# Gate-weight products placed among a transformer's first steps, and a weight pack loaded in two halves

**Profile.** The page is one execution under the profiler, slowest core; times in us unless marked ns, Lnnn a source line. Parts: engine busy times, 40 slices in busy tenths (PEclk is TensorE's granted clock), DMA queues, the critical chain, the costliest instruction groups (busy, mean ns, idle before and its releaser), DMA issues. The chain is left out here.

```text
span 889.4 us, 16595 instructions
## 1 busy us (share of the span) xinstructions
PE 778.8 (88%) x6298; PEld 562.8 (63%) x6298; DVE 515.6 (58%) x1623; ACT 362.3 (41%) x1001; POOL 209.0 (23%) x249
## 2 busy tenths in 40 slices
PE   4588987988989989889889889889789899999996
PEld 3346746757747756757657656666557796666664
DVE  1256576585685685675675675666563545444442
ACT  1314515515515425425325335334325245555553
POOL 2001322322222222213213124124122011222222
PEclk8588999998998999999989999989998989999999
DMA  9990000001000010000010000020037153223210
GB/s 370 340 289 1 1 2 2 2 12 35 1 12 1 1 45 2 2 12 2 1 45 2 1 12 2 1 83 2 1 134 293 83 168 42 39 44 47 46 25 1
DMA packets 23903, 49.01 MB, mean 55 GB/s; under 512 B 3676, under 2 KB 20352, under 8 KB 22288
## 3 DMA queue, kind: packets, MB, share of 16 engines
q1 hardware_dynamic: 17584, 41.23, 13.2%
q0 software_dynamic: 6096, 5.14, 4.0%
q10 hardware_dynamic: 144, 1.57, 0.5%
HBM read 31.97 MB, written 16.87 MB: 55 GB/s over the span
## 5 line engine op out<-in xcount | busy, mean ns | idle before, releaser
L488 PE MATMUL ps<-arena,xT 128*119 128x256 f32 (+3 forms) x240 | 73.8, 435 | 25.1 <-DVE xT L1219 16.1
L1553 PE MATMUL ps<-arena,xsT 128*128 x192 | 90.3, 592 | 0.0
L1050 POOL TENSOR_TENSOR rstd<-ve,roots 119x1 f32<-119x1 f32 (+1 forms) x60 | 34.8, 580 | 227.2 <-DVE ve L1138 227.0
L605 PE MATMUL ps<-arena,xT 128*119 128x512 f32 (+1 forms) x160 | 77.5, 610 | 0.0
L851 ACT ACTIVATE xT<-ps 128x238 f32<-128x238 f32 x70 | 25.9, 370 | 103.5 <-PE ps L472 103.2
L488 PEld LDWEIGHTS ps<-arena,xT 128*119 128x119 f32 (+1 forms) x240 | 41.0, 192 | 40.1 <-DVE xT L1219 20.2
L1690 POOL DMA_INDIRECT out_dram<-y,row_no x24 | 37.3, 1555 | 102.3 <-ACT y L1653 97.8
L888 ACT ACTIVATE area<-ps,mxh 119x119 f32<-119x119 f32 x160 | 43.2, 376 | 34.3 <-DVE mxh L1211 34.3
L1211 DVE TENSOR_REDUCE mxh<-ps 119x4 f32<-119x476 f32 (+1 forms) x80 | 45.5, 603 | 12.1 <-PE ps L559 11.8
L888 ACT ACTIVATE arena<-ps,mxh 119x119 f32<-119x119 f32 (+1 forms) x160 | 39.9, 351 | 27.6 <-DVE mxh L1211 27.6
L1553 PEld LDWEIGHTS ps<-arena,xsT 128*128 128x128 f32 x192 | 34.6, 190 | 24.2 <-issue 22.9
(11 more groups left out here) (321 smaller groups left out, 1753.2 us busy)
## 6 DMA issues: line engine op xcount, KB each, us to landing
arena<-in_experts SPq DMA_DIRECT2D x8, 1536.0 KB, 9.9
expert_rows<-blank_row SPq DMA_DIRECT2D x8, 1170.0 KB, 13.3
arena<-in_l SPq DMA_DIRECT2D x1, 3882.0 KB, 26.7
arena<-in_patches SPq DMA_DIRECT2D x10, 357.0 KB, 3.7
xs<-expert_rows SPq DMA_DIRECT2D x24, 130.0 KB, 2.1
arena<-in_l SPq DMA_DIRECT2D x1, 2789.0 KB, 12.1
arena<-in_l0f SPq DMA_DIRECT2D x1, 2700.0 KB, 18.0
arena<-in_experts ACTq DMA_DIRECT2D x1, 1536.0 KB, 7.6
```

What stands on the lines that cost most here:

```text
L488: last = mm(PS[u][:tk, bank, 0:n], xT[u][:, (at + c) * TOK:(at + c) * TOK + tk], w[:, c * n:(c + 1) * n], start=(c == 0), stop=(c == KC - 1))
L605: last = mm(PS[u][:tk, 1 + j % 3, :], xT[u][:, c * TOK:c * TOK + tk], C["w_exp0"][:, c * NE0 * E + j * 512:c * NE0 * E + (j + 1) * 512], s ...
L1050: G.tensor_tensor(rstd[u][:tk, :], ve[u][:tk, :], roots[:tk, 0:1], ALU.pow).then_inc(rstd_ready[half], 1)
L1553: last = mm(PS[u][:, 1 + p, :], xsT[u][:, c * 128:(c + 1) * 128], view(arena[:], e_at + (p * KC + c) * FF, [1, FF]), start=(c == 0), stop= ...
```

**Timings so far.**

- median of 3 runs: 891.84 us (889.46 to 892.65)
- the profiled execution's own time: 891.15 us
- its span: 889.4 us
- TensorE (PE) busy: 778.8 us, 88%
- VectorE (DVE) busy: 515.6 us, 58%
- ScalarE (ACT) busy: 362.3 us, 41%
- GpSimd (POOL) busy: 209.0 us, 23%
- granted TensorE clock, mean: 0.945
- pack `l0` (2789.0 KB), from issue to landing: 12.1 us
- `in_gk` and masks, from issue to landing: 6.2 and 5.9 us

**Computes.**

```python
h = _L0_tok_ref(x, L0_tok_W)
h = concatenate([cls_tok, h])
h = h + _L0_attn_ref(_layernorm(h), W_qkv, b_qkv, W_out, b_out)          # softmax attention
h = h + _L0_ffn_ref(_layernorm(h), in_proj_w, in_proj_b, ...)            # attention with rope, 8 linear experts
h = h + _L1_attn_ref(_layernorm(h), w_gate, w_q, w_k, ..., w_gk1, w_gk2) # gated linear attention, 4 memories
h = h + _L1_ffn_ref(_layernorm(h), Wr, Wg, Wu, Wd, Sg, Su, Sd)           # top-2 experts and a shared one
```

**Patch.** The gate products go from `once()` to `begin(0, 0)`, behind the token products, and ScalarE's three copies of them to the head of its program. The pack `l0` is loaded as two halves with a semaphore each (the first half is the first attention's, the second the other's), and the second group's patches are queued behind both. ScalarE's scaling of the two query biases moves behind its first copy. Each user of the second half waits for it.

```diff
+L0_SPLIT = sum(w for _, w in PACKS["l0"][:8])
...
     weave(b(0, 0, "begin_first"))
-    once()
     weave(f(0, 0, "front_first"), b(1, 0, "begin_first"))
...
-            for u in UU:
-                sp.dma_start(xp[u], xp_d[u]).then_inc(x_landed[u], 16)
+            sp.dma_start(xp[0], xp_d[0]).then_inc(x_landed[0], 16)
             sp.dma_start(pack["gk"][:LOW, :], packs_d["gk"][:LOW, :]).then_inc(landed["small"], 16)
             sp.dma_start(masks[:], masks_d).then_inc(landed["small"], 16)
-            sp.dma_start(pack["l0"], packs_d["l0"]).then_inc(landed["l0"], 16)
+            sp.dma_start(pack["l0"][:, 0:L0_SPLIT], packs_d["l0"][:, 0:L0_SPLIT]).then_inc(landed["l0"], 16)
+            sp.dma_start(pack["l0"][:, L0_SPLIT:], packs_d["l0"][:, L0_SPLIT:]).then_inc(landed["l0b"], 16)
+            sp.dma_start(xp[1], xp_d[1]).then_inc(x_landed[1], 16)
...
+            def fuse_gates():
+                pe.wait_ge(landed["small"], 32)
+                for n in range(GATES * KC):
+                    j, c = divmod(n, KC)
+                    last = mm(PS[1][:, n // 4, n % 4 * 128:(n % 4 + 1) * 128], C["wgk1T"][:LOW, j * E + c * 128:j * E + (c + 1) * 128],
+                              C["wgk2"][:LOW, j * 128:(j + 1) * 128], start=True, stop=True)
+                last.then_inc(fused, 1)
...
                 last.then_inc(tok_used[u], 1)
+                if (u, i) == (0, 0):
+                    fuse_gates()
                 yield
                 pe.wait_ge(norm["a"], nth(i, 0, 1, u))
                 turn(u, TOK, "a", chunks(xa[u], TOK))
...
             nc.scalar.preload_act_table_set("natural_log_exp_and_others")
-            act.wait_ge(landed["l0"], 16)
-            for k in (0, 1):
-                A(nbq[k][:], C[f"bqk{k}"][:, 0:KC], ACT.Copy, scale=-float(D0) ** -0.5).then_inc(bias_scaled, 1)
-            act.wait_ge(bias_scaled, 2)
+            act.wait_ge(fused, 1)
+            for b in range(2):
+                A(wgk[:, b * 512:(b + 1) * 512], PS[1][:, b, :], ACT.Copy)
+            A(wgk[:, 1024:GATES * KC * 128], PS[1][:, 2, 0:GATES * KC * 128 - 1024], ACT.Copy).then_inc(fuse_copied, 1)
...
+            def scale_biases():
+                act.wait_ge(landed["l0"], 16)
+                act.wait_ge(landed["l0b"], 16)
+                for k in (0, 1):
+                    A(nbq[k][:], C[f"bqk{k}"][:, 0:KC], ACT.Copy, scale=-float(D0) ** -0.5).then_inc(bias_scaled, 1)
+                act.wait_ge(bias_scaled, 2)
+
             def begin(u, i):
                 yield
                 copy_turn(u, "a", nth(i, 0, 1, u)).then_inc(turn_copied["a"], 1)
+                if (u, i) == (0, 0):
+                    scale_biases()
                 yield from copy_q(u, TOK, i, 0)
```

More of the change, by code:

```diff
@@ L238, in placed, with all_groups @@
         yield places[n]
-def all_groups(eng, name, begin, front, back, route, shared, once=lambda: None):
+def all_groups(eng, name, begin, front, back, route, shared):
     at = PLACES[name]
@@ L390, in tower_kernel @@
         bias_scaled = sem("bias_scaled")
+        landed["l0b"] = sem("landed_l0b")
         by_step, q_spread, fused, fuse_copied = (sem(n) for n in ("by_step", "q_spread", "fused", "fuse_copied"))
@@ L533, in front @@
                         yield
+                        pe.wait_ge(landed["l0b"], 16)
                         pe.wait_ge(norm["f"], nth(i, 0, LNF, u))
@@ L827, in shared @@
                 downed(TAIL_TILES - 1)
[L829 to L837, removed]
+            all_groups(pe, "pe", begin, front, back, route, shared)
         @block.scalar
@@ L1014, in shared @@
                     A(e, e, ACT.Exp).then_inc(sh_sig, 1)
[L1016 to L1022, removed]
+            all_groups(act, "act", begin, front, back, route, shared)
         @block.gpsimd
@@ L1064, in front @@
                     else:
+                        pool.wait_ge(landed["l0b"], 16)
                         pool.wait_ge(norm["f"], nth(i, 0, LNF, u))
@@ L1170, in split_keys @@
                 yield
-                dve.wait_ge(landed["l0"], 16)
+                dve.wait_ge(landed["l0b" if k else "l0"], 16)
                 dve.wait_ge(qkv[k], nth(i, k, 3, u))
@@ L1234, in front @@
                         dve.wait_ge(norm["f"], nth(i, 0, LNF, u))
+                        dve.wait_ge(landed["l0b"], 16)
                         TT(rq[u][:tk, :], xa[u][:tk, :], C["rope_cos"][:tk, :], ALU.mult)
```

**Forecast.** At its start the kernel was taken as a single chain, each engine waiting for the one before. Gains of 2.0 + 0.7 + 0.9, about 3.6 us, gave 888.3 us, range 886 to 891.5.

**Effect.** Run time stayed within half a per cent, down by 0.26%.

| | before | after |
|---|---|---|
| median, 20 executions each | 890.07 us | 888.26 us |
| lowest and highest | 888.63 to 895.07 us | 885.15 to 891.18 us |
| ratio, 95% interval | | 0.9974 (0.9964 to 0.9984) |
| profiled execution, its own time | 891.15 us | 887.23 us |
| its span | 889.4 us | 885.4 us |

By the ratio the change makes the kernel about 2.3 us faster (0.0026 of 890); the two medians lie 1.8 us apart. The spans of the two profiled executions lie 4.0 us apart, more than either, so they can't be read as if each stood for its kernel.

A forecast was written before the change was run, and what follows sets the result against it.

The forecast's parts named there:

- The products fit into TensorE's idle time ahead of the transposes: Kernel start, TensorE: the gate weights' 20 products, 2.49 us, fit almost exactly into 2.67 us idle before the transposes.
- The scores gain 2.0 us: First attention: scores directly follow the values' product, less about 0.5 us for its copy; exponentials gain 0.7 us more.
- ScalarE's wait for the pack ends: First layer: ScalarE copies transposes at about 15.2, not after the pack; products begin near 15.65, 0.9 us gained.
- the silent one: Start to end of token products: no change was forecast there, and the sum has no term for it.
- the sum of 3.6 us: Whole gain at the kernel's start: 2.0 + 0.7 + 0.9, about 3.6 us or 0.4%.
- a late landing: Kernel start: smaller transfers or half pack land late, holding TensorE's queue; with clock falls 2 to 5 us lost; slower 0.06.
- a lower clock: Kernel start: TensorE's clock falls in the new gaps; with late landings 2 to 5 us lost, 896.5 us; slower 0.06.
- the gates' part: First attention: moving gate products and copies gains scores about 2.0 us and exponentials 0.7 us more.
- the loads' part: First-layer pack load: ScalarE's wait ends, so query and key products begin 0.9 us earlier.
- Nothing later gives the time back: After the start: the about 3.6 us stays won, as late packs and second patches are needed only tens of us later.

**Why the prediction was right or wrong.**

The main cause of the gain is that the gate weights' 20 products, and ScalarE's three copies of them, no longer stand between the first values' product and the first attention's scores and exponentials. With them put back there, and all else as in the kernel after, the kernel took 891.47 us (ratio to before 1.0001, 0.9984 to 1.0019); the kernel after took 888.12 us on the same chip, 3.4 us less by the medians. With the gates moved, the biases scaled late and the loads queued as before, the kernel took 887.94 us against 890.46 us (ratio 0.9967, 0.9950 to 0.9984), which is the whole gain of the change. The traces show it in one place: from the end of the values' product to the first exponentials it took 3.69 us before and 3.87 us with the gates put back, and 1.10 to 1.14 us in all four profiles with the gates moved, about 2.6 us less.

*The products fit into TensorE's idle time ahead of the transposes.* Right. Before, 2.67 us stood idle there and the products took 2.49 us; after, they took 2.52 us and left 0.22 us.

*The scores gain 2.0 us, as the copy of the values takes back 0.5 us of the 2.49 us, and the exponentials 0.7 us more.* Right in its mechanism, and a little high in its size: from the end of the values' product to the first row minima it took 2.73 us before and 0.85 to 0.88 us in the four profiles with the gates moved, a gain of about 1.9 us. After, the second half of the scores' mask products waited for that copy, starting at 23.44 against 22.85 for the first half, and the exponentials followed the first minima by 0.26 us instead of 0.96 us.

*ScalarE's wait for the pack ends and the products of queries and keys gain 0.9 us, starting near 15.65 us.* The wait ended in every profile of a split pack, but most of the gain did not come. These products started at 16.57 us before, at 17.45 and 16.20 us in two executions of the kernel after, and at 16.28 us with the second patches put back ahead of the gate matrices and the masks: 0.9 us lost once, 0.3 to 0.4 us gained otherwise. With the gate copies ahead of the copy of the transposes they came 1.47 to 1.50 us after the start of the transposes, with the gate copies put back 1.09 us, so the move costs 0.4 us here, about as the forecast had it. Splitting the pack had no visible part in it. In each profile with a split pack the second half too had landed (near 15.0 to 16.0 us) before the copy of the transposes was done (16.15 to 17.39 us), and the transposes themselves ended later (15.15 to 16.37 us) than before (14.65 us). Only with the old queue and the pack whole did the chain reach the pack first: the copy was done at 15.36 us, and the products started when the pack landed, at 16.05 us. They gained 0.5 us there, as the scaling of the biases and the copy no longer stood between the landing and the products. What a half pack saves a chain that comes so early, no profile shows.

*The step that failed is the silent one, that everything up to the end of the token products stays as it was.* The term is missing from the sum of 3.6 us. With the gate matrices and the masks right behind the first patches in the queue, those patches landed at 7.84, 7.73 and 7.58 us in three profiles; with the second patches in between, at 6.89, 6.96 and 6.91 us. That is 0.8 us lost (mean of three against mean of three) at the head of the chain, about as much as the 0.9 us that the new loads were to bring. Putting the second patches back ahead and keeping the rest gave 887.14 us, the lowest median of all, but not apart from the change by its interval. The prediction had a late landing among its dangers, but of the smaller transfers and the half pack, for which no engine waited in the profile: the delay hit the transfer in front of them. The other half of that danger, a lower clock, came in one of the two profiles of the kernel after: its values' product took 1.91 us against 1.17 us before, and 1.03 us in the other.

So the gain was 2.3 us (1.4 to 3.2) instead of 3.6 us: the gates' part came nearly whole, the loads' part hardly. That the predicted 888.3 us lies so close to the measured 888.26 us is luck: the forecast was counted from the median of three executions, 891.84 us, and twenty gave 890.07 us, 1.8 us lower, which happens to make up for what the gain fell short.

*Nothing later gives the time back.* Right from the third group on, and open before it. From the third group's token products to the end, five further profiles took 766.9 to 767.5 us and the kernel before 767.1 us, so a gain at the start is passed on. Ahead of that point the clock moves single executions by more than the change does. The same kernel after, profiled twice, had its first exponentials at 24.06 and at 20.22 us. A rough check compares executions that had the same mean granted clock, on the chip of the experiments: at 0.945 the kernel before took 891.82 us (mean of 5) and the kernel after 890.40 us (4); at 0.949 the kernel before took 889.75 us (16) and the kernel after 888.08 us (3). The change is worth 1.4 and 1.7 us there. This can't split the gain into chain and clock, as the mean clock depends on the kernel too: none of 35 executions of the kernel before lies above 0.949, and 4 of 12 of the kernel after do.

What stays open is which of the transfers behind the first patches delays them, and by what. In the microsecond from 6 us the rate of all loads was 274 to 324 GB/s in the three profiles with the gate matrices and masks right behind the first patches, and 416 to 441 GB/s in the three with the second patches in between; a queue with the first half pack ahead of the gate matrices and masks wasn't tried. What the late scaling of the biases brings by itself is open too, as no kernel moved the gates without it.

**What to carry to other kernels.**

In the first tens of microseconds, where a single chain runs, look for work that doesn't depend on it but stands in an in-order engine's program in front of it, and put it into the idle time ahead of a wait of that engine; check the engine behind it as well, here ScalarE with its copies. When loads are reordered, look at what comes directly behind the transfer that starts the chain, not only at when the moved ones land. A wait that disappears from a profile is no gain by itself, as here the chain came later than what it had waited for: look at when the work behind the wait starts. And before a difference of two profiles is explained, follow a few fixed points through both: here 2.9 of 4.0 us lay in a stretch where both kernels did the same.

**What the hardware showed that was not expected.**

The granted clock of the first 25 us differs between executions of one program: from 16 to 25 us it was 0.62 in one and 0.97 in the other. The same 12 token products took 4.33 and 5.44 us in two executions of one kernel and 2.77 us later in each, where the granted clock was 1.00 (2.4 GHz); the query and key products took 3.77 us at a recorded 0.50 (1.2 GHz) and 2.04 us at 1.00. The Trainium skill, "TensorE: Matmul & The Clock Gate", section "What's actually happening", says that the number of slow products at a kernel's start is "run-variable"; these profiles agree, with 1.11 us between the token products of two executions of the same program.

The recorded clock isn't the whole truth at the very start. In the first profile of the kernel after it reads 1.00 from 6 to 13 us, although the token products took 453 ns each there (5.44 us for 12) and 231 ns later (2.77 us for 12). This fits the low level, unless the loads that then ran at some 400 GB/s slowed them; no run here tells the two apart. In the kernel before the products sped up from 4 to 6 a microsecond at about 10 us, with the loads going on at 469 and 513 GB/s, which speaks for the clock. The Trainium skill, "TensorE: Matmul & The Clock Gate", section "Seeing it yourself", warns that these records have been "observed to be unreliable"; the 453 ns beside a recorded 1.00 agree with that, if it was the clock.

Over whole executions the mean granted clock goes with the time: over 20 of the kernel after, their correlation is -0.88: 889.75 us at 0.945 (mean of 6), 885.81 us at 0.950 (mean of 4), 887.66 us at 0.951 (mean of 3). Between the first two lie 3.9 us, between executions of one kernel and more than the change brings.
